# Another order of the pieces of a batch in an attention and mixture-of-experts kernel

### What is the reference?

```python
qkv = x @ w_qkv.T                                   # x: 8 x 256 x 128, fp32
q, k, v = heads(qkv)                                # 16 heads of 8
att = softmax(where(0 <= i - j < 128, q @ k.T / sqrt(8), -inf))
x1 = layernorm(x + (att @ v) @ w_out.T)
probs = softmax(x1 @ router_w)                      # 8 experts, the top 2 are kept
top_p, top_e = top_k(probs, 2)
h = gelu(x1 @ w_in[e] + b_in[e])                    # per kept expert e
y = sum_over_kept(top_p * (h @ w_out[e] + b_out[e]))
return layernorm(x1 + y)
```

### What does the change do?

Pieces move to other slots, the order within a slot changes on the TensorE, the ScalarE and the VectorE, and the turned outputs (`turn_output`, `normalise`) and the turned attention change banks with each other; `x1` is turned in `misc[1]` in all batches but the last. In numbers of slots from a batch's start: values 12 to 10 (their copy 12 to 11), copy of the output 22 to 21, turn of the output 23 to 22, its normalisation 24 to 22, turn of the attention 25 to 23, output projection 26 to 24, turn of `x1` 30 to 28 (its copy 30 to 29), logits 31 to 30, split of `x1` 31 to 34. The subtraction behind the projection of queries and keys moves from -13 to -12. The TensorE's first scores stand ahead of the turned ones. On the VectorE the maxima stand ahead of all but the split of `x1`. The sums of the last batch but one move from behind the slots into them.

```diff
@@ -40,9 +40,9 @@
...
 
-TURN_MAX, VALUES, S2, PV = 8, 12, 11, 15
-COPY_O, TURN_O, TURN_ATTN, PROJECT_OUT, TURN_X1, LOGITS = 22, 23, 25, 26, 30, 31
-PROJECT_QK, STACK = -14, -8
+TURN_MAX, VALUES, S2, PV = 8, 10, 11, 15
+COPY_O, TURN_O, TURN_ATTN, PROJECT_OUT, TURN_X1, LOGITS, SPLIT_X1 = 21, 22, 23, 24, 28, 30, 34
+PROJECT_QK, SUBTRACT, STACK = -14, -12, -8
 LAST_S1, LAST_S2 = 8 * B - 1, 8 * B - 1 + S2
...
@@ -235,6 +235,10 @@
...
 
+        def x1_bank(b):
+
+            return misc[1] if b + 1 < B else misc[0]
+
         def projection_bank(b):
...
@@ -453,7 +457,7 @@
...
                     mask_probs(*n)
-                b = batch_at(slot, PROJECT_OUT + 1)
+                b = batch_at(slot, PROJECT_OUT + 2)
                 if b is not None:
...
@@ -532,7 +536,7 @@
...
                     act.wait_ge(projected, b)
-                nc.scalar.activation(attn_t[:, :], misc[0][:, 0:T], ACT.Copy).then_inc(attn_copied, 1)
+                nc.scalar.activation(attn_t[:, :], misc[1][:, 0:T], ACT.Copy).then_inc(attn_copied, 1)
 
...
@@ -540,13 +544,13 @@
...
                     act.wait_ge(logits_ready, b)
-                nc.scalar.activation(x1_t[:, :], misc[0][:, 0:T], ACT.Copy).then_inc(x1_copied, 1)
+                nc.scalar.activation(x1_t[:, :], x1_bank(b)[:, 0:T], ACT.Copy).then_inc(x1_copied, 1)
 
...
                 nc.scalar.activation(logits[:, 2 * b:2 * b + 2, :],
-                                     misc[0][:, 0:2 * NX].rearrange("p (n e) -> p n e", n=2), ACT.Copy).then_inc(logits_copied, 1)
+                                     x1_bank(b)[:, 0:2 * NX].rearrange("p (n e) -> p n e", n=2), ACT.Copy).then_inc(logits_copied, 1)
 
...
@@ -577,8 +581,8 @@
...
                     exponentials(*n)
-                for offset, piece in ((TURN_MAX, copy_max), (TURN_ATTN, copy_attention), (PROJECT_QK, take_top), (PROJECT_QK + 1, take_middle),
-                                      (VALUES, pad_v), (COPY_O, copy_output), (TURN_X1, copy_x1), (LOGITS, copy_logits)):
+                for offset, piece in ((TURN_MAX, copy_max), (PROJECT_QK, take_top), (VALUES + 1, pad_v), (SUBTRACT, take_middle),
+                                      (TURN_X1 + 1, copy_x1), (COPY_O, copy_output), (LOGITS, copy_logits), (TURN_ATTN, copy_attention)):
                     b = batch_at(slot, offset)
...
@@ -727,7 +731,7 @@
...
 
-                turned = misc[1][:, :].rearrange("p (n t j c) -> p n t j c", n=2, t=2, j=4)
+                turned = misc[0][:, :].rearrange("p (n t j c) -> p n t j c", n=2, t=2, j=4)
                 dve.wait_ge(o_turned, b + 1)
...
@@ -821,9 +825,24 @@
...
             for slot in range(LAST_S2 + 1):
-                b = batch_at(slot, TURN_O + 1)
+                b = batch_at(slot, SPLIT_X1)
+                if b is not None:
+                    split_x1(b)
+                n = jobs_at(slot)
+                if n is not None:
+                    take_maxima(*n)
+                b = batch_at(slot, SUBTRACT + 1)
+                if b is not None:
+                    take_low(b)
+                b = batch_at(slot, TURN_O)
                 if b is not None:
                     normalise(b)
+                b = batch_at(slot, TURN_MAX - 1)
+                if b is not None:
+                    split_max(b)
+                b = batch_at(slot, PROJECT_OUT)
+                if b is not None:
+                    first_residual(b)
                 b = batch_at(slot, PROJECT_OUT + 1)
...
@@ -831,21 +850,6 @@
...
                     first_norm(b)
-                n = jobs_at(slot)
-                if n is not None:
-                    take_maxima(*n)
-                b = batch_at(slot, TURN_MAX - 1)
-                if b is not None:
-                    split_max(b)
-                b = batch_at(slot, PROJECT_OUT)
-                if b is not None:
-                    first_residual(b)
-                b = batch_at(slot, PROJECT_QK + 2)
-                if b is not None:
-                    take_low(b)
-                b = batch_at(slot, TURN_X1 + 1)
-                if b is not None:
-                    split_x1(b)
                 if slot == LAST_S1 + 2:
...
@@ -920,8 +924,6 @@
...
 
-            first_stats(B - 2)
-            first_moments(B - 2)
             first_norm(B - 2)
...
@@ -991,9 +993,11 @@
...
 
-                if b == 1:
+                if b == 0:
+                    pe.wait_ge(part_low, 2)
+                elif b == 1:
                     pe.wait_ge(v_padded, 4)
-                elif b:
+                else:
                     pe.wait_ge(resid_done, b - 1)
...
@@ -1105,10 +1109,10 @@
...
                 turned = misc[0][:, :].bitcast(BF16)
-                if b >= 3:
-                    pe.wait_ge(logits_copied, b - 2)
-                elif b:
-                    pe.wait_ge(part_low, b + 2)
+                if b >= 2:
+                    pe.wait_ge(normed, 4 * b - 4)
+                else:
+                    pe.wait_ge(part_low, b + 3)
                 pe.wait_ge(max_split, b + 1)
...
@@ -1117,25 +1121,25 @@
...
 
-                if b + 1 < B:
-                    pe.wait_ge(v_padded, 4 * b + 8)
-                else:
-                    pe.wait_ge(resid_done, b)
+                if b + 4 < B:
+                    pe.wait_ge(part_low, b + 5)
+                elif b + 1 < B:
+                    pe.wait_ge(max_copied, b + 2)
                 pe.wait_ge(o_copied, b + 1)
...
                     for t in range(2):
-                        last = nc.tensor.transpose(misc[1][:, (2 * n + t) * P:(2 * n + t + 1) * P], o_t[:, t, n * P:(n + 1) * P], ident[:, :])
+                        last = nc.tensor.transpose(misc[0][:, (2 * n + t) * P:(2 * n + t + 1) * P], o_t[:, t, n * P:(n + 1) * P], ident[:, :])
                 last.then_inc(o_turned, 1)
...
 
-                if b + 2 < B:
-                    pe.wait_ge(max_copied, b + 3)
+                if b:
+                    pe.wait_ge(logits_copied, b)
                 else:
-                    pe.wait_ge(logits_copied, b)
+                    pe.wait_ge(v_padded, 8)
                 pe.wait_ge(normed, 4 * b + 4)
                 for n in range(2):
-                    last = nc.tensor.transpose(misc[0][:, n * P:(n + 1) * P], attn[:, n, :], ident[:, :])
+                    last = nc.tensor.transpose(misc[1][:, n * P:(n + 1) * P], attn[:, n, :], ident[:, :])
                 last.then_inc(attn_turned, 1)
...
@@ -1147,18 +1151,18 @@
...
 
-                if b + 5 < B:
-                    pe.wait_ge(part_low, b + 6)
+                if b + 2 < B:
+                    pe.wait_ge(v_padded, 4 * b + 12)
                 pe.wait_ge(x1_done, 2 * b + 2)
                 for n in range(2):
-                    last = nc.tensor.transpose(misc[0][:, n * P:(n + 1) * P], x1[:, 2 * b + n, :], ident[:, :])
+                    last = nc.tensor.transpose(x1_bank(b)[:, n * P:(n + 1) * P], x1[:, 2 * b + n, :], ident[:, :])
                 last.then_inc(x1_turned, 1)
...
                 for n in range(2):
-                    last = mm(misc[0][:, n * NX:(n + 1) * NX], x1_t[:, n * P:(n + 1) * P], router_sb[:, :], start=True, stop=True)
+                    last = mm(x1_bank(b)[:, n * NX:(n + 1) * NX], x1_t[:, n * P:(n + 1) * P], router_sb[:, :], start=True, stop=True)
                 last.then_inc(logits_ready, 1)
...
@@ -1226,23 +1230,18 @@
...
             for slot in range(LAST_S2 + 1):
+                n = jobs_at(slot)
+                if n is not None:
+                    scores(*n)
                 n = pair_at(slot)
...
                     keep_warm(2)
-                n = jobs_at(slot)
-                if n is not None:
-                    scores(*n)
 
...
                     turn_max(b)
-                b = batch_at(slot, TURN_ATTN)
-                if b is not None:
-                    if b == 0:
-                        pe.wait_ge(out_w_loaded, 16)
-                    turn_attention(b)
                 b = batch_at(slot, PROJECT_OUT)
...
@@ -1252,31 +1251,34 @@
...
                         pe.wait_ge(part_low, 2)
-                    elif b < 5:
+                    else:
                         pe.wait_ge(max_copied, b - 2)
-                    else:
-                        pe.wait_ge(attn_copied, b - 4)
                     project_qk(b)
...
                     project_v(b)
+                b = batch_at(slot, SUBTRACT)
+                if b is not None:
+                    subtract_top(b)
                 b = batch_at(slot, TURN_X1)
...
                     turn_x1(b)
-                b = batch_at(slot, TURN_O)
-                if b is not None:
-                    turn_output(b)
                 b = batch_at(slot, LOGITS)
...
                     route_logits(b)
+                b = batch_at(slot, TURN_O)
+                if b is not None:
+                    turn_output(b)
                 n = quad_at(slot)
...
                     weigh_values(*n)
-                b = batch_at(slot, PROJECT_QK + 1)
```

(7 more changed lines are left out.)

### What did one profiled run look like?

One profiled execution on the slowest core, in us unless ns is written; L12 is line 12 of the kernel. 1 busy time (PEld: TensorE's weight loads), 2 busy tenths in 40 slices (PEclk: granted clock), 3 DMA queues, 4 the chain that ended last, 5 costly groups with the idle time before them and its releaser, 6 DMA issues. The chain is left out here.

```text
span 194.8 us, 6184 instructions
## 1 busy us (share of the span) xinstructions
PE 169.4 (87%) x2450; PEld 121.5 (62%) x2460; DVE 154.8 (79%) x468; ACT 114.6 (59%) x216; POOL 84.1 (43%) x157
## 2 busy tenths in 40 slices
PE   7579887988989989889999899989999979999950
PEld 3354454655656656556656544558988869999950
DVE  6985959669598698697988999635798869898793
ACT  4542056687686766876857757564353784564720
POOL 7960006556563655746738366561043002603003
PEclk9999999999999999999999999999999999999997
DMA  5589594194780882955901000000000000020011
GB/s 142 148 232 222 168 242 132 53 212 125 158 226 11 176 206 72 214 160 110 218 13 57 2 8 0 3 0 0 5 0 0 3 27 27 0 59 0 3 53 54
DMA packets 23127, 17.25 MB, mean 89 GB/s; under 512 B 1827, under 2 KB 21179, under 8 KB 23099
## 3 DMA queue, kind: packets, MB, share of 16 engines
q1 hardware_dynamic: 23099, 16.87, 35.2%
HBM read 9.35 MB, written 7.34 MB: 86 GB/s over the span
## 5 line engine op out<-in xcount | busy, mean ns | idle before, releaser
L486 ACT ACTIVATE probs<-st 128x768 f32<-128x768 f32 x59 | 47.9, 811 | 23.8 <-PE st L1067 20.6
L443 POOL TENSOR_SCALAR_AFFINE_SELECT probs<-probs 128x1024 f32<-128x1024 f32 x32 | 35.1, 1097 | 57.4 <-ACT probs L486 57.3
L713 DVE TENSOR_REDUCE max_parts<-score_banks 128x2 f32<-128x384 f32 x64 | 32.6, 550 | 4.6 <-PE score_banks L1041 4.2
L594 ACT ACTIVATE hid<-score_banks,b_in_sb 128x512 f32<-128x512 f32 x32 | 21.9, 687 | 21.0 <-PE score_banks L1173 20.9
L716 DVE TENSOR_REDUCE max_parts<-score_banks 128x4 f32<-128x512 f32 x32 | 20.6, 686 | 13.6 <-PE score_banks L1041 13.6
L1067 PE MATMUL st<-stack 51*64 51x256 bf16 (+1 forms) x472 | 21.2, 254 | 6.2 <-ACT probs L486 5.7
L1030 PE MATMUL score_banks<-edges,ident_bf 64*64 64x256 bf16 (+1 forms) x192 | 19.0, 296 | 4.5 <-DVE max_parts L713 3.4
L1089 PE MATMUL o_bank<-probs,v 128*32 128x256 f32 x256 | 20.4, 391 | 0.0
L445 POOL TENSOR_SCALAR_AFFINE_SELECT probs<-probs 128x512 f32<-128x512 f32 x32 | 20.3, 634 | 0.0
L1067 PEld LDWEIGHTS st<-stack 51*64 51x64 bf16 (+1 forms) x472 | 8.6, 104 | 18.7 <-ACT probs L486 11.8
L860 DVE SCALAR_TENSOR_TENSOR x_rows<-st,gate,x_rows 128x128 f32<-128x128 f32 x64 | 18.1, 344 | 2.4 <-PE st L1187 2.0
(11 more groups left out here) (136 smaller groups left out, 331.2 us busy)
## 6 DMA issues: line engine op xcount, KB each, us to landing
stack<-scratch SPq DMA_DIRECT2D x28, 192.0 KB, 4.0
scratch<-parts SPq DMA_DIRECT2D x16, 192.0 KB, 4.0
scratch<-parts SPq DMA_DIRECT2D x24, 128.0 KB, 3.8
x_rows<-x SPq DMA_DIRECT2D x4, 256.0 KB, 5.6
out<-y_sb SPq DMA_DIRECT2D x8, 128.0 KB, 1.8
x_t_sb<-x_t SPq DMA_DIRECT2D x3, 256.0 KB, 4.8
w_in_sb<-w_in SPq DMA_DIRECT2D x1, 512.0 KB, 5.8
w_out_sb<-w_out SPq DMA_DIRECT2D x1, 512.0 KB, 7.9
```

The source lines that it names most:

```text
L443: pool.affine_select(out=own, in_=own, compare_op=ALU.is_ge, fill=0.0, base=0, pattern=[[0, 2], [0, 4], [1, P]], channel_multiplier=-1).th ...
L486: nc.scalar.activation(probs[g][:, :, two, :].rearrange("p k j c -> p j k c"), pair_banks(PAIRS * b + p)[:, :, 0:3 * P].rearrange("p j (k ...
L594: nc.scalar.activation(hid[e % 2][:, :], hid_bank[e % 2], ACT.Gelu_apprx_tanh, bias=b_in_sb[:, e:e + 1]).then_inc(gelu_done, 1)
L713: nc.vector.tensor_reduce(top[:, 1, r, pair:pair + 2], bank[:, 0:384].rearrange("p (h c) -> p h c", h=2), X_AXIS, ALU.max, negate=True).th ...
```

### How long did it take before?

| | before |
|---|---|
| median of 3 runs | 197.1 us (196.51 to 197.11) |
| profiled execution | 196.5 us, its span 194.8 us |
| PE busy | 169.4 us (87%) |
| DVE busy | 154.8 us (79%) |
| ACT busy | 114.6 us (59%) |
| POOL busy | 84.1 us (43%) |
| granted TensorE clock | 0.994 of full speed |

### What was expected?

TensorE and ScalarE were taken to wait for each other in the slots, some 9 us idle; 3 us and 1 us won, less about 1 us for the output's copy, net 3 us: 197.1 to 194.1 us, range 190.8 to 197.8 us.

### Did it help?

Run time went down by 1.3%.

| | before | after |
|---|---|---|
| median of 20 runs | 197.03 us (196.51 to 197.6) | 194.82 us (192.74 to 197.17) |
| ratio to before | | 0.9871, 95% interval 0.9848 to 0.9895 |
| profiled execution, its span | 196.5, 194.8 us | 194.36, 192.6 us |
| start of the last exponential | 127.51 us | 125.40 us |
| from there to the end of the span | 67.3 us | 67.2 us |

The kernel is 1.3% faster. The engines have as much to do as before, and the experts behind the last exponential take as long; 2.1 of the 2.2 us of the span lie in the slots. The times after spread more than those before, roughly with the granted clock: three runs at 192.74 to 192.77 us had a mean clock of 0.993, the runs between 194.7 and 195.3 us one of 0.970 to 0.985. Four runs above 196 us (clock 0.967 or 0.968) are left out of the ratio; the medians in the table are those of all 20 runs, and differ by 1.1%.

A forecast was written before the change was run, and what follows sets the result against it.

The forecast's parts named there:

- Slots are as long as the larger of their TensorE work and the loop between turned scores and exponential: Slots with exponentials: none shorter than some 1.35 us; much TensorE work lasts longer (2.07 us), light ones leave it idle.
- The terms of the sum: TensorE idle, 25 to 115 us: half of 6.2 us ahead of turned scores goes, a third of 3.1 ahead of first.
- The output's copy as a tight place on the ScalarE: ScalarE: the copy, one slot sooner, stands behind the copy of x1 and ahead of the next exponential; costs about 1 us.
- The new order on the VectorE as a gain: VectorE: maxima go ahead of normalisation, statistics and take_low; the first scores had waited 0.73 us for maxima behind other work.
- The experts keep their length: Experts behind the slots: TensorE-bound, length unchanged; the statistics taken out of their start are VectorE work off that path.
- The other side, 199.0 us: Busy VectorE and blocked ScalarE queue delay exponentials 0.3 us more per batch than won; chance of over 0.3% slower 0.20.

### Why was the prediction right, and where it was off?

The forecast was 194.1 us against 197.1, and 194.82 was measured: the direction holds, and the gain is 2.2 us instead of 3. The main cause of the 1.3% is that a full batch of eight slots takes 12.1 us instead of 13.4, with the same TensorE work in it (11.8 and 11.9 us busy). An interval here is the time from one slot's exponential to the next. Of the 1.27 us per batch, 0.66 us come from the interval in which the first scores had waited 0.73 us for maxima, 0.45 us from the one that lost the turn of the attention, and 0.31 us from the one that lost the output projection. The gain needs two parts of the change together: the pieces in other slots, and the maxima first on the VectorE. With the slots alone the kernel took 197.82 us, with the maxima first alone 203.75 us, with both and the TensorE's old order 194.64 us, against 197.03 us before.

Part of the closeness is luck. Between the exponentials of slots 19 and 64 the change won 4.8 us, more than the forecast had for the whole run. Against it stand 1.6 us lost up to slot 19, 1.0 of them in one interval with the clock low, and 1.1 us lost behind slot 64, none of them in the forecast. In the three runs that took 192.74 to 192.77 us, at a mean clock of 0.993, the gain is 3.8 us against the fastest run before (196.51 us) and 4.3 us against the median, and the forecast is too small.

- **Slots are as long as the larger of their TensorE work and the loop between turned scores and exponential, some 1.35 us.** Right in the main. Before, four of eight intervals were 1.3 to 1.4 us and the others 1.8 to 2.3 us; after, six are 1.33 to 1.45 us and two 1.84 and 1.95 us. One of the four long ones before, 2.02 us, was long by the wait for maxima and not by work. That the TensorE's busy time stayed at 169 us says that work was spread, not removed. The forecast misread one move: the logits do not part from the turn of the output; both went from slot 7 to slot 6 of a batch, away from the product with the values.
- **The terms of the sum.** Half of the idle time ahead of the turned scores was to go, 3 us; 2.4 us went (6.2 to 3.8 us). A third of that ahead of the first scores was to go, 1 us; 2.5 us went (3.1 to 0.6 us), the term that was sized too small. Left out was that pauses move: the turn of `x1` now waits 2.3 us for its norm, and 1.6 us of what is left ahead of the turned scores is a wait for row maxima on their way through memory. In slots 51 to 58, where no query and key projection falls, that wait leaves a gain of only 0.36 us (12.45 to 12.09 us).
- **The output's copy as a tight place on the ScalarE, 1 us.** Right in kind and about in size. The interval into slot 6 grew from 1.29 to 1.45 us, and in it the ScalarE goes from the copy straight on to the exponential, without idle time (a copy of 0.60 us from 80.33 us, the exponential at 80.81 us): some 0.15 us in each of six batches, about 1 us. No run isolated it.
- **The new order on the VectorE as a gain.** This was the weak step. The forecast counted the maxima's new place only as the end of the wait for them, and put no cost beside it. Alone in the old slots it cost 7 us: the normalisation fell behind two reductions and the turn of the attention, due a slot later, waited 1.16 us in each batch, 5.8 us in five; some 1.4 us more were a stretch at the lower clock in the profiled run. The slots alone moved the wait for the maxima to the first scores of slot 2 (0.53 us), ahead of the fullest slot, and lost 0.9 us. The new slots give the distance that the new order uses up. The sum came out near because both were there.
- **The clock.** Not in the forecast at all. The profiled run of the changed kernel (194.36 us) has the granted clock at 0.50 from about 34 to 37 us, behind a stretch (28 to 33 us) in which the TensorE stood idle 2.2 of 5 us. With idle matmuls put into that stretch and behind the first scores of slot 0, the kernel took 193.32 us in the median against 194.82 us, and the profiled run had no such dip. So the idle matmuls are worth 1.5 us. That the changed kernel's other slower runs had the same dip is likely and not shown: they were not profiled.
- **The experts keep their length.** Right: 67.3 and 67.2 us from the last exponential to the end. But the ten slots ahead of them became 1.1 us longer (16.45 to 17.56 us from the exponential of slot 64 to that of slot 74). In the trace the turn of `x1` waits 0.90 us there for a norm that starts at 113.01 us, when the VectorE is through with splitting the expert weights and `x1`, and GpSimd with the factor that the norm needs (112.97 us); which of the two held it is open. The turn of the attention waits 0.77 us there for its normalisation, and a turned-scores pair 0.30 us for its maxima. This is read from the trace only; no run isolated it.
- **The other side, 199.0 us.** The delay by copies blocked on TensorE work of the same slot did not come beyond the term above.

The Trainium skill, in "PSUM — Partial Sum Buffer", section "Engine vs sequencer instructions", says that the queues of the ScalarE and the VectorE are strictly first in, first out, and that matmuls start in program order. The runs agree: with the maxima first in the old slots, a normalisation that stood behind one more slot's reductions came later, and the TensorE's work behind the turn of the attention came later with it (1.16 us).

### What carries over to other kernels?

In a pipeline of slots, a new order within a slot and a new slot for a piece are one change: an order that favours one consumer takes distance from another. What is worth 1.3% together cost 0.5% (the slots alone) and 3.7% (the maxima first alone) here. Before a piece is put behind others on an engine, count the slots to its next reader. See, too, how much idle time the fullest engine has left in one period: at 11.8 of 12.1 us, another order of the pieces has little more to give in a full batch. And when pauses move into a stretch that had been kept busy, read the granted clock there over several runs, not one: the spread of the times is the first sign.

### What did the runs show of the hardware?

The granted clock went to its lower level with pauses of about 1.2 us at most. In the changed kernel it was at 0.50 from about 34 to 37 us, behind 5 us with 2.2 us of idle time in pieces of 0.19 to 0.92 us. With idle matmuls behind the pieces of slots 11 to 14 alone it was at 0.50 at 16 to 19 us, behind a pause of 1.01 us ahead of slot 0's scores and one of 0.68 us ahead of slot 1's. With the maxima first in the old slots it was at 0.50 at 80 to 82 us, in the middle of the batches, behind a pause of 1.16 us; the same pause at 63.53 us, one batch earlier, had left it at 1.00.

It does not follow from the busy time of the stretch alone. With the whole change but the TensorE's new order of the scores, the engine was busy 3.02 of 5 us at 28 to 33 us, nearly as little as the 2.77 us of the changed kernel, and the clock stayed at 1.00. And at 14 to 16 us the changed kernel was busy 0.32 and 0.84 us and kept the clock, the one with slots 11 to 14 filled 0.38 and 0.84 us and lost it. The Trainium skill, in "TensorE: Matmul & The Clock Gate", section "A second HAM failure mode: psum-queue depth-cycling", describes a kernel whose short pauses between groups of matmuls were enough to move the clock between its levels; these traces agree, with the level at 0.50 behind pauses of 0.92, 1.01 and 1.16 us at most.
